# One layer of a language model on one core: the own-key term of attention in two row halves, another order of each group, and two filler matmuls a group

## What was changed

- The own-key term: the weighted values of a pair's second sequence go to rows 64 to 127 (`v_even`, `p_diag`, `pv_even` are held in 128 rows), and the matmul with the identity leaves `attend` for `own_key(g, p)`, which issues two matmuls, one on each half of the rows, into the two banks of `ps_z`.
- The rank of the picks is summed in `ps_g0` instead of `ps_g1`.
- The orders of the loop bodies on all four engines are changed.
- `stream_between` issues one bf16 matmul of 512 columns into `ps_z`, twice a group.

```diff
-        v_even = sb("v_even", [HALF, GB, H, DH + 1])
+        v_even = sb("v_even", [P, NP, H, DH + 1])
-        p_diag = sb("p_diag", [HALF, NP, 2 * H])
+        p_diag = sb("p_diag", [P, NP, H])
-        pv_even = sb("pv_even", [HALF, NP, 2 * H, DH + 1])
+        pv_even = sb("pv_even", [P, NP, H, DH + 1])
...
+            def stream_between(g):
+                wait(pe, h2_ready[1], g)
+                keep_streaming(ps_z[:, 0, :], 1)
...
             def attend(g, b):
...
-                wait(pe, pv_ready[b // 2], g + 1)
                 for j in range(4):
-                    mm(ps_z[:, par, j * w:(j + 1) * w], probs_t[:, par, j, :], v_odd[:, b, j, :, :], start=(j == 0))
-                mm(ps_z[0:HALF, par, 0:4 * w], ident[0:HALF, 0:HALF],
-                   pv_even[:, b // 2, par * H:(par + 1) * H, :].rearrange("p h d -> p (h d)"),
-                   start=False).then_inc(z_done[b], 1)
+                    last = mm(ps_z[:, par, j * w:(j + 1) * w], probs_t[:, par, j, :], v_odd[:, b, j, :, :],
+                              start=(j == 0), stop=False)
+                last.then_inc(z_done[b], 1)
+
+            def own_key(g, p):
+                wait(pe, pv_ready[p], g + 1)
+                passed_by(pe)
+                for par in range(2):
+                    at = slice(par * HALF, (par + 1) * HALF)
+                    last = mm(ps_z[0:HALF, par, 0:H * (DH + 1)], ident[at, at],
+                              pv_even[at, p, :, :].rearrange("p h d -> p (h d)"), start=False)
+                last.then_inc(own_done, 1)
...
             def rank(g):
...
-                at = ps_g1[:, 384:384 + GB * NE]
+                if there(g, 2):
+                    wait(pe, gz_ready, g + 3)
+                    wait(pe, exp_ready, 3 * (g + 2) + 1)
+                else:
+                    wait(pe, v_ready[2], NG)
+                at = ps_g0[:, 384:384 + GB * NE]
...
             def own_values(g, p):
...
-                wait(dve, z_done[2 * p + 1], g)
-                dve.tensor_tensor(pv_even[:, p, :, :], v_even[:, 2 * p:2 * p + 2, :, :].rearrange("p b h d -> p (b h) d"),
-                                  bc(p_diag[:, p, :], DH + 1), ALU.mult).then_inc(pv_ready[p], 1)
+                wait(dve, own_done, 2 * g + p - 1)
+                dve.tensor_tensor(pv_even[:, p, :, :], v_even[:, p, :, :], bc(p_diag[:, p, :], DH + 1), ALU.mult).then_inc(pv_ready[p], 1)
```

More of the change, by code:

```diff
@@ L227, in lm_tower_kernel @@
                 "o_ready"))
-        ends_ready, x_cut, x_split = sem("ends_ready"), sem("x_cut"), sem("x_split")
+        ends_ready, own_done, x_split = sem("ends_ready"), sem("own_done"), sem("x_split")
         experts_loaded, high_ready, low_ready = sem("experts_loaded"), sem("high_ready"), sem("low_ready")
@@ L523, in _ @@
             mask_product(1)
+            mask_own(1)
             for i in range(0, 2 * NE, 4):
@@ L573, in body @@
             def body(g):
[L575 to L578, removed]
                 if there(g, 2):
@@ L582, in body @@
                     route(g - 2)
-                    send(g - 2, 0, 4)
                 if there(g, 2):
                     mask_cast(g + 2)
+                    mask_product(g + 2)
                 if there(g, -2):
+                    fill(g - 2)
+                if there(g, 2):
+                    mask_own(g + 2)
+                if there(g, -2):
+                    send(g - 2, 0, 4)
                     send(g - 2, 4, 8)
-                if there(g, 2):
-                    mask_product(g + 2)
             body(0)
@@ L597, in _ @@
             body(NG - 1)
+            route(NG - 2)
             fill(NG - 2)
-            route(NG - 2)
             send(NG - 2, 0, 4)
@@ L717, in turn_y @@
                 wait(pe, v_ready[3], g)
-                wait(pe, slot_ready, g - 1)
+                wait(pe, pick_step, 12 * (g - 2) + 1)
                 for b in range(GB):
@@ L728, in keys @@
                     wait(pe, gz_ready, g + 1)
+                    wait(pe, slot_ready, g - 1)
                 for r in (2 * i, 2 * i + 1):
@@ L883, in _ @@
             even_qk(0, 0)
+            pe.wait_ge(dve_const, QKV_AT)
             even_qk(0, 1)
@@ L889, in body @@
                 scores(g, 0)
+                values(g, 0)
                 diagonal(g)
-                values(g, 0)
-                values(g, 1)
+                values(g, 2)
                 if there(g, -1):
                     project_out(g - 1, 1)
-                values(g, 2)
-                values(g, 3)
                 if there(g, 1):
                     tok_weighted(g + 1)
+                values(g, 1)
+                stream_between(g)
+                if there(g, 1):
+                    tok_neighbors(g + 1)
                 scores(g, 1)
                 turn_probs(g, 0)
-                if there(g, 1):
-                    tok_neighbors(g + 1)
+                values(g, 3)
+                stream_between(g)
+                turn_probs(g, 1)
                 attend(g, 0)
[L904 to L908, removed]
                 if there(g, 1):
@@ L911, in body @@
                 attend(g, 1)
-                turn_probs(g, 2)
                 if there(g, 1):
                     h_bias(g + 1)
-                turn_z(g, 0)
+                own_key(g, 0)
+                if there(g, -1):
+                    gate_y(g - 1)
                 if there(g, 1):
                     tok_w2(g + 1)
-                project_out(g, 0)
+                turn_probs(g, 2)
+                if there(g, -1):
+                    gate(g - 1)
+                turn_z(g, 0)
+                if there(g, 2):
+                    tok_embed(g + 2)
+                project_out(g, 0)
+                turn_probs(g, 3)
+                if there(g, 1):
+                    turn_y(g + 1)
+                attend(g, 2)
+                attend(g, 3)
                 if there(g, -1):
                     rank(g - 1)
[L921 to L927, removed]
+                own_key(g, 1)
                 if there(g, 1):
@@ L942, in _ @@
             project_out(NG - 1, 1)
-            wait(pe, v_ready[2], NG)
-            keep_streaming(ps_g0[:], 10)
+            wait(pe, sub_ready[1], NG)
+            keep_streaming(ps_scores[:, 0, :], 10)
             gate_y(NG - 1)
-            keep_streaming(ps_g0[:], 2)
+            keep_streaming(ps_scores[:, 0, :], 2)
             gate(NG - 1)
-            keep_streaming(ps_g0[:], 11)
+            keep_streaming(ps_scores[:, 0, :], 11)
             rank(NG - 1)
@@ L955, in _ @@
             last.then_inc(cnt_psum, 1)
-            keep_streaming(ps_g0[:], 14)
+            keep_streaming(ps_scores[:, 0, :], 14)
             wait(pe, dve_route, 1)
@@ L962, in _ @@
             last.then_inc(table_psum, 1)
-            keep_streaming(ps_g0[:], 67)
+            keep_streaming(ps_scores[:, 0, :], 67)
             wait(pe, table_ready, 1)
@@ L978, in turn @@
                     keep_streaming(ps_g0[:], 2)
-                wait(pe, x_split, i * QB + q + 1)
+                wait(pe, x_split, 2 * (i * QB + q) + 2)
                 passed_by(pe)
@@ L1171, in values @@
                 wait(act, pv_ready[b // 2], g)
-                act.activation(v_even[:, b, :, 0:DH], bank[0:HALF, 0:2 * P].rearrange("p (h d) -> p h d", d=DH),
+                act.activation(v_even[b % 2 * HALF:(b % 2 + 1) * HALF, b // 2, :, 0:DH], bank[0:HALF, 0:2 * P].rearrange("p (h d) -> p h d", d=DH),
                                ACT.Copy).then_inc(v_ready[b], 1)
@@ L1224, in _ @@
             key_query()
-            tok_nbr(1)
+            high_parts(0)
             whole_y(0)
-            high_parts(0)
             keys(0, 0)
@@ L1232, in _ @@
             values(0, 0)
+            values(0, 2)
+            tok_nbr(1)
+            tok_wt(1)
             values(0, 1)
-            values(0, 2)
-            own_softmax(0, 0)
+            tok_squares(1)
             def body(g):
                 softmax(g, 0)
-                if there(g, -1):
-                    gate_squares(g - 1)
                 if there(g, 1):
-                    tok_wt(g + 1)
+                    rstd(g + 1, ss_a, rs_a, a_stats, a_rstd, z_ready)
+                own_softmax(g, 0)
                 turn_probs(g, 0)
+                values(g, 3)
+                turn_probs(g, 1)
                 if there(g, -1):
@@ L1247, in body @@
                 if there(g, 1):
[L1248 to L1251, removed]
+                    tok_exp(g + 1)
+                    tok_sigmoid(g + 1)
+                own_softmax(g, 1)
+                softmax(g, 1)
                 if there(g, -1):
                     gate_y(g - 1)
-                turn_probs(g, 1)
-                softmax(g, 1)
                 if there(g, 1):
-                    tok_exp(g + 1)
-                    tok_sigmoid(g + 1)
+                    h_squares(g + 1)
                 turn_probs(g, 2)
+                if there(g, 1):
+                    set_resid(g + 1)
                 turn_z(g, 0)
```

(93 more changed lines are left out.)

## What the kernel has to compute

```python
# 64 sequences of 128 tokens, width 64
h = tok(x, adj_mask, rel_dist)                 # embedding, neighbour sum, w1, layer norm, silu, w2
# attention, 8 heads of 32; h is layer-normed first
allowed = (j < i) & (j % 2 == 1) | (i == j)    # the odd keys before a query, and its own key
scores  = where(allowed, q @ k.T * scale, -inf)
z       = softmax(scores) @ v
h       = h + z @ W_O + b_O
# feed-forward: each token goes to its 2 best of 16 experts
h       = h + sum over the two of p_e * ((silu(n @ w1_e) * (n @ w2_e)) @ w3_e)   # n: layer norm of h
```

## The kernel as it stood

| | before |
|---|---|
| time, median of 3 runs | 712.22 us (709.34 to 712.33) |
| the profiled execution's own time | 711.59 us |
| its span in the profile | 709.8 us |
| PE (TensorE matmul) busy | 591.4 us, 83% |
| DVE (VectorE) busy | 406.8 us, 57% |
| ACT (ScalarE) busy | 355.1 us, 50% |
| POOL (GpSimd) busy | 379.7 us, 53% |

### Its profile

How to read it: one execution, slowest core, us unless ns; L and a number is a source line. 1 busy time by engine, 2 the same in 40 slices (tenths; PEclk the granted TensorE clock), 3 DMA queues, 4 the chain that set the end, 5 groups by cost and what they waited for, 6 DMA issues and landing times.

```text
span 709.8 us, 15613 instructions
## 1 busy us (share of the span) xinstructions
PE 591.4 (83%) x3962; PEld 452.2 (64%) x3963; DVE 406.8 (57%) x1101; ACT 355.1 (50%) x850; POOL 379.7 (53%) x485
## 2 busy tenths in 40 slices
PE   3889999999999999998998998789988879888800
PEld 2557777777777777777777776544676757676600
DVE  4654867866866866866866866641333333333305
ACT  1345775775765765775775775411333343333300
POOL 6521365465465465465465344162577777777750
PEclk9979999999999999999999999999988799888955
DMA  3930110110110110110110000012252222221019
GB/s 81 181 63 1 31 37 28 44 40 22 43 41 21 43 41 21 43 43 19 43 44 27 12 24 15 13 38 51 50 176 60 57 59 59 52 53 31 27 43 334
DMA packets 74755, 37.43 MB, mean 53 GB/s; under 512 B 54054, under 2 KB 66726, under 8 KB 74598
## 3 DMA queue, kind: packets, MB, share of 16 engines
q1 hardware_dynamic: 63382, 25.44, 15.5%
q0 software_dynamic: 8704, 9.06, 4.0%
q10 hardware_dynamic: 2640, 2.58, 1.2%
HBM read 22.73 MB, written 14.32 MB: 52 GB/s over the span
## 4 chain that ended last, share of the span: by engine, by line
PE 57%; DVE 15%; issue 12%; ACT 8%; POOL 4%; DMA 2%; DVEq 1%; SPq 1%; POOLq 0%; ACTq 0%
PE bank L622 20%; PE ps_scores L622 12%; PE ps_z L622 11%; PE bank L1007 3%; PE bank L798 3%; ACT v_odd L1170 3%; PE bank L982 2%; ACT v_even L1172 2%; POOL expert_out L612 2%; PE bank L820 2%; DVE parts_t L1508 2%; PE bank L720 2%; PE bank L670 1%; ACT parts_t L1144 1%; DMA ew_high<-expert_out 1%
## 5 line engine op out<-in xcount | busy, mean ns | idle before, releaser
L612 POOL DMA_INDIRECT expert_out<-y_rows,ends x144 | 140.4, 975 | 63.8 <-issue 40.3
L567 POOL DMA_INDIRECT sorted_rows<-rows,slot_u x128 | 131.5, 1027 | 51.4 <-issue 41.8
L454 POOL TENSOR_SCALAR one_hot<-ids_sb,atom_no 100x512 bf16<-100x512 int32 x16 | 25.8, 1612 | 114.4 <-PE bank L622 102.4
L622 PE MATMUL ps_z<-v_odd,probs_t 128*128 128x66 f32 x512 | 67.5, 275 | 1.2 <-ACT probs_t L1187 0.7
L622 PEld LDWEIGHTS ps_z<-v_odd,probs_t 128*128 128x128 f32 x512 | 62.1, 191 | 2.5 <-issue 1.3
L1170 ACT ACTIVATE v_odd<-bank 64x128 f32<-64x128 f32 x128 | 35.2, 275 | 38.3 <-PE bank L622 36.4
L1319 ACT ACTIVATE x_t<-bank 128x512 fp32r<-128x512 f32 x36 | 21.5, 597 | 59.6 <-PE bank L982 58.8
L622 PE MATMUL bank<-ew_sb,probs 128*128 x288 | 45.6, 309 | 1.9 <-ACT probs L1325 1.2
L1187 ACT ACTIVATE probs_t<-bank 128x512 f32<-128x512 f32 x64 | 38.1, 595 | 16.2 <-PE bank L798 14.6
L622 PEld LDWEIGHTS bank<-ew_sb,probs 128*128 128x128 f32 x288 | 41.1, 219 | 6.0 <-issue 3.4
L1785 DVE TENSOR_TENSOR g_sb<-probs_t,ps_scores 128x512 f32<-128x512 f32 x18 | 12.4, 687 | 54.7 <-ACT probs_t L1332 54.7
(11 more groups left out here) (256 smaller groups left out, 1473.6 us busy)
## 6 DMA issues: line engine op xcount, KB each, us to landing
pads<-sorted_rows SPq DMA_DIRECT2D x142, 33.0 KB, 1.8
rel_sb<-_fside_BSS_rel_dist_dram SPq DMA_DIRECT2D x32, 128.0 KB, 2.7
ids_sb<-in_x_dram SPq DMA_DIRECT2D x16, 200.0 KB
expert_out<-y_rows,ends POOLq DMA_INDIRECT x144, 2.2
ew<-in_L_ffn_w_dram SPq DMA_DIRECT2D x4, 512.0 KB, 10.1
sorted_rows<-rows,slot_u POOLq DMA_INDIRECT x128, 2.2
out_dram<-resid SPq DMA_DIRECT2D x32, 64.0 KB
resid<-out_dram ACTq DMA_DIRECT2D x1, 2048.0 KB
```

Of the source, the lines that this page charges most:

```text
L454: pool.tensor_scalar(one_hot[:].rearrange("p b (two t) -> p b two t", two=2), ids_sb[:].rearrange("p b (t two) -> p b two t", two=2), atom ...
L567: pool.indirect_dma_start(sorted_rows, bass.IndirectOffsetOnAxis(ap=slot_u[:, k, b:b + 1], axis=0), rows[:, k, b, :], None).then_inc(rows_ ...
L612: pool.indirect_dma_start(expert_out, bass.IndirectOffsetOnAxis(ap=ends[:, q, u, 1:2].bitcast(U32), axis=0), y_rows[:, q, u, :], None).the ...
L622: return pe.matmul(out, lhsT, rhs, start=start, stop=stop, skip_group_check=True)
```

## On the chip

The edit saved 1.6% of the run time.

The changed kernel takes 699.74 us (median of four runs, 698.31 to 700.28) against 711.32 us for the kernel before beside it: a ratio of 0.9837, 95% interval 0.9808 to 0.9867.

A forecast was written before the change was run, and what follows sets the result against it. TensorE was taken to limit the group stage; -1.2 (halves) + 0.6 (fillers) - 1.1 (waits gone) + 0.7 (new waits) = -1.0 us a group, over 15 or 16 groups about 15 us off 712.22: 697 us, range 681 to 715.

The forecast's parts named there:

- The row halves: Own-key product in a group: two matmuls side by side on row halves take 0.7 us a pair, 1.4 for 2.62, 1.2 saved.
- The order's waits: TensorE's waits in a group: those for zn and parts_t, 1.1 us, should go; 0.7 us charged for possible new ones.
- The value copies: TensorE's waits of 0.42 and 0.56 us a group for the value copies were to stay, a bank's next user following as soon.
- The new waits: Waits that may come at gate_y and tok_w2, whose chain through ScalarE and VectorE gets tighter: 0.7 us a group charged.
- The fillers: Two 512-column matmuls a group cost 0.3 us each, 0.6 us a group on TensorE's path unless they fall into a wait.
- The sum times 15 or 16 groups: A gain of 1.0 us a group over 15 or 16 groups takes about 15 us off 712.22, giving 697 us.
- The way to slower: New order's hand-overs (softmax behind residual add, probability turns before first sum) cost 1.5 us a group more: about 720 us; slower 0.19.

## Looking back

### Why the prediction held, and where its terms did not

**The main cause** of the 1.6% is the new order of the loop bodies, not the own-key matmuls in two row halves. The order alone (all four engines' bodies, the own-key matmuls gathered in pairs, the rank in its new bank, but the own-key term serial and no fillers) took 703.10 us, 0.9882 of the kernel before (0.9846 to 0.9918), and a group fell from 26.55 to 25.77 us; the halves put in beside it bring it to 25.41, and the fillers back to 25.60. The halves alone, in the old order, made a group longer, 26.90 us, and the fastest run took 724.57 us. Which move within the order does it wasn't isolated: TensorE's, VectorE's, ScalarE's and GpSimd's bodies and the rank's bank changed together.

**Forecast and time.** 697 us was forecast and 699.74 measured. For a group a gain of 1.0 us was summed up and 0.95 measured (26.55 to 25.60 us). That the sum comes so near is luck: its terms are wrong in both directions (halves 1.2 us forecast and 0.36 measured, order 0.4 and 0.78, fillers 0.6 lost and 0.19).

**The row halves, reckoned at 1.2 us a group.** The work fell as reckoned: the own-key matmuls keep TensorE busy 1.33 us a group in place of 2.62. The step that failed is to take work saved as time saved. Of the 1.3 us of busy time, 0.42 came from issuing the two matmuls of a pair back to back, which the order does by itself; the overlap of the halves saves the other 0.88 (a pair takes 0.66 us, and 1.10 with the serial term put back), and of this 0.36 us reached the end (25.77 to 25.41 us); part of the rest became waits, idle time going from 1.98 to 2.24 us a group. In the old order all of it did and more: TensorE's busy time fell by 1.1 us a group and its idle time rose by 1.4. The own-key matmuls there had covered the time in which `gate_y` and `turn_y` wait for other engines: with the halves alone TensorE waits 0.6 us at each of the two places, where it had hardly waited. Which chain of hand-overs makes the group 0.35 us longer still is open. That two matmuls on different rows of the array overlap is also what the Trainium skill says ("TensorE: Matmul & The Clock Gate", section "The mechanism"); the trace agrees, 0.66 against 1.10 us a pair.

**The order's waits, reckoned at 1.1 us saved and 0.7 new.** The net of 0.4 was too small: the order alone gave 0.78 us a group. About half goes with the 0.42 us of pairing, which the prediction booked under the halves; idle time fell by 0.33 (2.31 to 1.98). The wait for `parts_t` ahead of the keys (0.47 us) went, as forecast, but with the halves in, one of 0.17 us for `slot`, which the rank's new bank asks for, stands in its place. The one ahead of turning `zn` (0.66 us) only shrank, to about 0.4, and is now put down to `probs_t`. The value copies did not keep theirs, 0.42 and 0.56 us: one wait of 0.25 is left. The new waits did not come at `gate_y` and `tok_w2`, but at the second turn of probabilities, the neighbour product and the rank, 0.2 to 0.3 us each.

**The fillers, reckoned at 0.6 us a group.** They cost 0.19 us a group, since each stands ahead of a wait: without them the waits for `probs_t` and `weighted_t` grew from 0.3 and 0.2 us to 0.5 each, a group took 25.41 us in place of 25.60, and the kernel 698.25 us. The prediction's half sentence, "unless they fall into a wait", was the case.

**The sum times 15 or 16 groups.** The gain did reach the last group, whose `diagonal` begins 14.8 us earlier, near the 15 forecast. The step that failed was to add nothing behind it: 3.5 us were given back. The last picks come 16.4 us earlier, but the eight scatters of the group before, the transfers that put its rows in the order of the experts and that keep GpSimd from 445.72 to 458.41 us, are not done, and `slot_u` waits 3.91 us for them; so the first rows for the experts are ready only 12.2 us earlier. These scatters start late by the order itself: it puts the picks of the group before 17.18 us behind the last `diagonal`, where they stood 14.61 us behind it. TensorE meanwhile idles 5.60 us and falls to a granted clock of 0.50, so that the 67 filler matmuls ahead of the experts end 2.07 us behind the rows. With ten fillers fewer the transposes began 0.15 us behind the rows, and the kernel took 695.99 us. The experts themselves were 1.0 us shorter.

**The way to slower.** A loss of 1.5 us a group to hand-overs in the new order was named; it did not come, and TensorE's idle time is smaller than before there (1.77 us a group with all of the change in, 2.31 before). In the old order the halves alone did lose by waits, 0.35 us a group, and by a lower clock in three groups.

### What to carry to other kernels

When an engine's matmul is made cheaper, look at what stands behind it in that engine's order: if the next instruction waits for another engine, the matmul was covering that wait, and its time comes back as idle time. Make the order carry the saving first, then price the saving in that order. And follow a gain per group to the place where the next stage takes over: there a chain on another engine, here eight scatters a group on GpSimd, can have a length that the gain does not touch, and the order that brings the gain can start that chain later.

### What the runs showed of the hardware that was not expected

TensorE's clock fell in the middle of the group stage without a long wait. With the row halves alone in the old order no wait of TensorE between 104 and 404 us was over 0.8 us, and yet the granted clock was 0.53 from 272 to 276 us and 0.50 from 276 to 279, the level of 1.2 GHz, and back at 0.99 from 279 to 284. The kernel before, and those in the new order with and without fillers, kept 1.00 over the whole 300 us. The Trainium skill ("TensorE: Matmul & The Clock Gate", section "A second HAM failure mode: psum-queue depth-cycling") tells of another kernel in which the clock went back and forth though the engine idled only briefly between groups of matmuls; this trace agrees, with waits of 0.3 to 0.8 us. Why the clock fell in these three groups and not in the others wasn't isolated.

Two float32 matmuls of 64 rows and 264 columns took 1.10 us issued back to back on the same rows, and 2 x 0.66 us apart, each with the sums in front of it: about 0.2 us of busy time a pair is saved by the pairing alone.
